# A graph network's message gathers: bound of the indices and its register taken out

### What is the reference?

```python
x = _layernorm(x + L0(x, edge_attr, ...))          # sum, max, mean of edge_attr by dst, then an MLP
...
msgs = v[src] * edge_weight[:, None]
agg = jax.ops.segment_sum(msgs, dst, num_segments=v.shape[0])
h = agg + epsilon * v
h = jax.nn.relu(_layer_norm(h @ w1.T + b1, g1, beta1))
h = jax.nn.relu(_layer_norm(h @ w2.T + b2, g2, beta2))
...
x = _layernorm(x + h)
```

### What was edited?

In `phase2` of the GpSimd program the gathers are given no bound for their indices, and the wait for their buffers is a plain wait on the semaphore, without the register operation. The gathers of phase 1 and the helper stay as they are.

```diff
@@ phase2(s), block.gpsimd @@
                 for half in range(1 if i == 0 else 0, 2):
 
-                    last_row = wait_for_bound(msg_ps, i * 2 - 2 + half, NP - 1)
+                    wait(pool, msg_ps, i * 2 - 2 + half)
                     for g in range(half * 4, min(half * 4 + 4, GROUPS - (s == STEPS - 1))):
                         for c in range(COLS):
                             pool.indirect_dma_start(gath[g][:, c, :], None, x1_d,
                                                     bass.IndirectOffsetOnAxis(
                                                         ap=src_t[s % 2][:, g * COLS + c:g * COLS + c + 1], axis=0),
-                                                    bounds_check=last_row, oob_is_err=False
                                                     ).then_inc(gath_in[g], 16)
```

### What did one profiled run look like?

How to read it: one execution, slowest core, us unless ns; L and a number is a source line. 1 busy time by engine, 2 the same in 40 slices (tenths; PEclk the granted TensorE clock), 3 DMA queues, 4 the chain that set the end, 5 groups by cost and what they waited for, 6 DMA issues and landing times.

```text
span 2073.3 us, 47522 instructions
## 1 busy us (share of the span) xinstructions
PE 1904.1 (92%) x18054; PEld 1715.3 (83%) x18054; DVE 1569.5 (76%) x2701; ACT 486.2 (23%) x1396; POOL 1280.4 (62%) x1245
## 2 busy tenths in 40 slices
PE   1699999999999998999999899999899899999896
PEld 1689999999999998888788887888788787888884
DVE  7688888888878886766778687777778687776764
ACT  3112222222222222222222222222122222222221
POOL 4655555534343422777777777777777777777770
PEclk9999999999999998999999999999999999999997
DMA  6878888887777762333333333333333333333330
GB/s 181 296 261 278 278 277 277 271 270 268 268 265 270 265 206 73 102 108 105 104 110 108 109 107 112 107 108 106 105 110 109 108 105 111 108 108 103 106 105 14
DMA packets 196349, 335.92 MB, mean 162 GB/s; under 512 B 55750, under 2 KB 149947, under 8 KB 196207
## 3 DMA queue, kind: packets, MB, share of 16 engines
q0 software_dynamic: 73600, 216.28, 33.4%
q1 hardware_dynamic: 115292, 111.22, 16.8%
q10 hardware_dynamic: 7314, 6.50, 0.9%
HBM read 379.06 MB, written 14.34 MB: 190 GB/s over the span
## 4 chain that ended last, share of the span: by engine, by line
PE 64%; DVE 15%; DVEq 7%; POOL 6%; issue 5%; DMA 2%; ACT 1%; SPq 0%; ACTq 0%; POOLq 0%
PE hidA L905 17%; PE hidA L773 11%; PE hidB L773 10%; PE zb L805 8%; DVEq L1254 7%; POOL arena L694 6%; PE segA L848 3%; PE segA L750 3%; PE maxb L935 2%; PE wide L889 1%; PE zb L923 1%; PE misc L889 1%; PE segB L762 1%; PE segA L860 1%; DVE arena L1481 1%
## 5 line engine op out<-in xcount | busy, mean ns | idle before, releaser
L694 POOL DMA_INDIRECT arena<-x_d,src_t x908 | 927.5, 1021 | 336.4 <-issue 269.2
L905 PEld LDWEIGHTS hidA<-by_node,x_sb 128*128 128x128 f32 x4116 | 468.0, 192 | 15.8 <-issue 13.6
L905 PE MATMUL hidA<-by_node,x_sb 128*128 128x128 f32 x4116 | 474.2, 275 | 1.1 <-ACT by_node L1137 0.8
L674 POOL DMA_INDIRECT arena<-attr_in,ell_idx x245 | 274.0, 1118 | 101.4 <-issue 60.0
L1549 DVE TENSOR_TENSOR arena<-arena 128x3072 f32<-128x3072 f32 x147 | 297.3, 2023 | 10.2 <-DMA arena<-attr_in,ell_idx 2.9
L666 POOL CAST ell_idx<-idx_f 128x6 int32 (+1 forms) x49 | 15.9, 324 | 283.7 <-DVE chunk_max L1551 264.5
L805 PE MATMUL zb<-first_layer,hT 128*128 128x256 f32 x784 | 177.4, 379 | 0.7 <-ACT hT L1075 0.7
L805 PEld LDWEIGHTS zb<-first_layer,hT 128*128 128x128 f32 x784 | 145.1, 190 | 18.8 <-issue 0.9
L889 PE MATMUL wide<-arena 128*128 128x98 f32 x816 | 115.4, 287 | 29.4 <-DVE arena L1485 24.9
L889 PEld LDWEIGHTS wide<-arena 128*128 128x128 f32 x816 | 106.1, 200 | 42.6 <-DVE arena L1485 27.4
L1137 ACT ACTIVATE by_node<-wide 128x392 f32<-128x392 f32 x168 | 83.7, 498 | 216.9 <-PE wide L889 214.9
(11 more groups left out here) (226 smaller groups left out, 3501.3 us busy)
## 6 DMA issues: line engine op xcount, KB each, us to landing
arena<-attr_in SPq DMA_DIRECT2D x98, 768.0 KB, 8.2
arena<-x_d,src_t POOLq DMA_INDIRECT x908, 2.8
xT_b<-xT_in SPq DMA_DIRECT2D x49, 128.0 KB, 8.1
xn_b<-x_in SPq DMA_DIRECT2D x49, 128.0 KB, 8.5
x_d<-x_sb ACTq DMA_DIRECT2D x49, 128.0 KB, 8.1
y_out_d<-onehot SPq DMA_DIRECT2D x49, 128.0 KB
arena<-attr_in,ell_idx POOLq DMA_INDIRECT x245
rinv_b<-rinv_d SPq DMA_DIRECT2D x49, 48.0 KB, 9.4
```

The lines of the kernel that those rows point to most:

```text
L674: pool.indirect_dma_start(ell[s.par][:, lo * EF:(lo + (CHUNK if j < FULL else TAIL)) * EF], None, t["attr"], bass.IndirectOffsetOnAxis(ap= ...
L694: pool.indirect_dma_start(gath[g][:, c, :], None, x1_d, bass.IndirectOffsetOnAxis(ap=src_t[s % 2][:, g * COLS + c:g * COLS + c + 1], axis= ...
L905: mm = pe.matmul(aggb[:, k * P:(k + 1) * P], x1_sb[:, q, k * P:(k + 1) * P], adj[:, q, :], start=(q == order[0] and k == 0), stop=(q == or ...
```

### What were the times without the change?

| | before |
|---|---|
| median of 3 runs | 2077.57 us |
| the profiled execution's own time | 2075.18 us |
| its span in the trace | 2073.3 us |
| TensorE matmuls busy | 1904.1 us (92%) |
| VectorE busy | 1569.5 us (76%) |
| GpSimd busy | 1280.4 us (62%) |
| granted TensorE clock, mean | 0.976 |
| chain that ended last | PE 64%, DVE 15%, DVEq 7%, POOL 6%, issue 5% |

### What was expected?

It took the chain of waits to run mostly through TensorE: 2077.6 us less at most 9.7 us of waits for gathers, plus what returns as waits for VectorE, about 6 us net, giving 2071 us, range 2063 to 2080.

### What happened to the run time?

Change in run time: -0.26%.

The changed kernel took 2072.51 us (median of 9 runs, 2070.95 to 2075.55) against 2077.57 us before (9 runs, 2075.15 to 2082.30): ratio 0.9974, 95% interval 0.9965 to 0.9983. That is 5.06 us less.

The account below looks back on a forecast made before the run.

Parts of the forecast that it names:

- GpSimd's pace falls by 10 to 80 ns a gather: Message phase: GpSimd's 1.30 us from gather to gather falls by some 10 to 80 ns, an estimate without a profile row.
- Register operations as a part of the saving: GpSimd, message phase: the change removes register operations, twice in a step, besides each gather's bound comparison; no separate size given.
- A saving adds up over the gathers, because GpSimd does not wait for buffers: Message phase: GpSimd is full, so each gather's saving accumulates; at 25 ns it is 9 us ahead after 360 gathers.
- a lead of 25 ns a gather after 360 gathers: Message phase: GpSimd would be 9 us ahead by then, about where TensorE's waits for gathers end.
- Those waits are all that lies on the path, at most 9.7 us: TensorE's waits for gathers, 9.7 us in all, are the most that can come off 2077.6 us.
- Less what turns up again as waits for VectorE, about 6 us net: Part of the at most 9.7 us saved returns as waits for VectorE, leaving about 6 us net.
- the term of some 4 us: The part of the 9.7 us expected to return as waits for VectorE, leaving about 6 us net.
- A gather 20 % shorter would bring no more than one 3 % shorter.: Message phase: beyond a small shortening of each gather, further shortening was claimed to gain nothing more.
- Nothing is won at the end: Last gather, issued at 2018.8 us, is taken up by TensorE at 2029.6 us behind its own matmuls; no further gain.
- The strongest way to a slower kernel: Unbounded gathers take GpSimd code 40 ns longer: 36 us less some 8 us slack, about 2106 us; slower by over 0.2%: 0.13.
- The 7.3 us read as possible waits for a buffer: GpSimd's idle time in the message phase put down to a TensorE release, the only part that could be buffer waits.

### Why was the prediction right, and where one step of it missed?

The time was forecast at 2071 us, in 2063 to 2080, and is 2072.51 us. The main cause of the 5.06 us: without a bound each gather takes GpSimd 946 ns instead of 998, and so TensorE waits 2.5 us for gathers in the message phase instead of 9.7, and keeps its upper clock where it had lost it behind two of these waits (1.93 us instead of 3.3 to 3.4 for the same 32 matmuls). All but 0.3 us of the waits lay in the first two fifths of the phase.

- **GpSimd's pace falls by 10 to 80 ns a gather.** It fell by 52 ns, in the busy time of the gather; the gap of 0.30 us to the next one is unchanged. The Trainium skill, page "DMA: Bandwidth & Descriptors", section on SWDGE, HWDGE and iDMA, says that for a DMA issued from GpSimd one of its cores runs code to compute the descriptors' bytes. Whether the 52 ns are a comparison for each of the 128 indices in that code, or something else that the bound brings with it, no run here shows. The time from issue to landing had a median of 2.8 us with bounds, and the same without them where a quarter of the gathers was left out.
- **Register operations as a part of the saving.** They were named beside the comparison, without a size. With the register operation out of the loop and the bound kept, the kernel took 2078.03 us against 2077.96, and gathers stayed at 998 ns. That term is zero.
- **A saving adds up over the gathers, because GpSimd does not wait for buffers.** Right. Without bounds in the first 12 of 29 message steps alone the kernel took 2070.19 us against 2077.96, all of the gain; without them in the last 17 alone 2078.76 us, nothing, although these gathers were as short. GpSimd can start the phase only after a wait of 59 us, until x1 is stored; that its lateness comes from there is read from the trace and not tested. TensorE feels it until about 1300 us (9.4 of its 9.7 us of waiting). By the 9th group of message matmuls, at about 1000 us, the changed kernel was 7.4 us ahead. The forecast worked with a lead of 25 ns a gather after 360 gathers, where the waits end; but 7.8 of the 9.7 us of waiting lie before 1007 us, within some 150 gathers, where 25 ns make only 4 us and the measured 52 ns make 8. At 25 ns the gain would have been smaller than forecast by this estimate.
- **Those waits are all that lies on the path, at most 9.7 us.** Not contradicted as a ceiling: with a quarter of the gathers left out, TensorE waited for none and the time was 10.4 us under the one before (ratio 0.9960, interval 0.9944 to 0.9975). The waits also cost something behind them, which the sum did not have: after a wait of 3.15 us the next 32 matmuls took 3.32 us at the lower clock, against 1.93 us, and after one of 3.01 us they took 3.40 us. So a ceiling somewhat above 9.7 us is possible too.
- **Less what turns up again as waits for VectorE, about 6 us net.** The net came out near, and its reason missed; that is in part luck. The waits for VectorE hardly grew (24.9 to 25.2, 13.4 to 14.0, 11.6 to 11.9 us for the three largest). Between the two profiled executions the lead was 8.0 us at 1284 us, and 4.1 us of it went within 70 us, where TensorE's granted clock was 0.88 and 0.74 in two stretches in which it had been 1.00 and 0.85 before. The change did not cause this: with the bound kept in every gather and only the register operation moved out of the loop, the trace has the lower clock at the same place, behind the same wait of 2.62 us (3.59 us for the matmuls that took 1.98), and falls 3.9 us behind there. Against that trace the changed kernel is still 7.0 us ahead at the last group of message matmuls. So nothing here shows the term of some 4 us that the forecast took off (9.7 us less about 6 net), and what the waits cost through the clock, which it left out, went the other way. Why the medians differ by only 5.06 us (3.5 to 7.3 by the interval) stays open; how often each kernel's executions lose the clock there was not measured.
- **"A gather 20 % shorter would bring no more than one 3 % shorter."** Open: a quarter fewer gathers gave 10.4 us and the change 5.06 us, with intervals that overlap, and the change left 2.5 us of waits, so that there was something left to win.
- **Nothing is won at the end.** Right, as the traces read: GpSimd issued its last gather 11.4 us earlier, and TensorE reached the matmuls on it only 3.4 us earlier.
- **The strongest way to a slower kernel** (a gather 40 ns longer, 36 us less 8 us of slack, 2106 us) did not happen. Its way of reckoning held, with a slack twice as large: with memsets that made GpSimd's pace 52 ns a gather slower, 48 us in all, the kernel before took 2110.62 us against 2079.25, so 31 of the 48 us arrived and the slack was some 16 us.
- **The 7.3 us read as possible waits for a buffer** were none: none of the 24 was over 0.3 us, which is the gap between any two gathers.

### What carries over to other kernels?

Where two engines need the same time for a step, savings on the one that isn't at the end of the chain are worth about the waits that it still causes, with what the clock loses behind them: 44 us less on GpSimd gave 5 us, while 48 us more cost 31 us. Find the stretch in which these waits lie; here shorter gathers in the first 12 of 29 steps gave everything. To test what an engine's pace is worth, add time to it, and look in its timeline whether the added work didn't slip into a gap. And before a difference between two single traces is put down to the change, look for it in a trace of a kernel that lacks the change: the 4.1 us between 1284 and 1353 us stood there as well.

### What did the hardware show that was not expected?

- Between two gathers GpSimd shows 0.30 us without work, in every kernel here. A memset of 0.12 us on the same engine fits in at no cost; one of 0.33 us costs 0.20 us. Two register operations a step cost nothing that could be measured either (2078.03 against 2077.96 us).
- A bound for 128 indices costs 52 ns (998 against 946 ns), 5% of the gather.
- Equal waits don't cost the same: behind a wait of 2.62 us TensorE kept its upper clock in the kernel before (four 512-column matmuls in 1.98 us), and behind a wait of the same 2.62 us at the same place it didn't where only the register operation was moved (3.59 us). In the changed kernel it was 3.44 us behind 2.71 us.
